# A gated delta-rule block with FFN on eight cores: 32-row blocks turned on VectorE, masks added before the exponential, K norms from turned K, whole F32 projections, Q taps on GpSimd

### What is the reference?

```python
def l2norm(x, eps=1e-06):
    return x * jax.lax.rsqrt(jnp.sum(x * x, axis=-1, keepdims=True) + eps)

# gated delta rule per head, chunks of CH = 64 (HK = HV = 16 heads, DK = DV = 128)
q = l2norm(q); k = l2norm(k); q = q * dk ** (-0.5)
v_beta = v * beta[..., None]; k_beta = k * beta[..., None]
gc = jnp.cumsum(g.reshape(b, h, n, CH), axis=-1)
decay = jnp.where(lower_incl, jnp.exp(gc[..., :, None] - gc[..., None, :]), 0.0)
Tm = -jnp.einsum('bhnik,bhnjk->bhnij', k_beta, k) * decay
Tm = jnp.where(strict_lower, Tm, 0.0)
inv = solve_triangular(eye - Tm, eye, lower=True, unit_diagonal=True)
u = inv @ v_beta;  w = inv @ (k_beta * exp(gc))
def step(S0, xs):
    attn = where(lower_incl, (q_i @ k_i.T) * dec, 0)
    v_new = u_i - w_i @ S0
    out_i = (q_i * exp(gc_i)) @ S0 + attn @ v_new
    S1 = S0 * exp(g_last) + (k_i * exp(g_last - gc_i)).T @ v_new

# attention: hidden_states (4, 256, 256)
qkvz = hidden_states @ W_qkvz            # 16 heads x (q, k, v, z) of 128
y = silu(causal depthwise conv of 4 taps over q, k, v)
beta = sigmoid(b_gate); g = -exp(A_log) * softplus(a + dt_bias)
core = chunk_gated_delta_rule(qh, kh, vh, g, beta)
core = norm_weight * rmsnorm(core) * silu(z)
attn_out = core.reshape(b, s, HV * DV) @ W_out

# ffn: weights rounded to (-1, 0, 1) * mean(|W|); E = 1024
hidden = silu(x @ wu.T) * (x @ wg.T);  ffn_out = hidden @ wd.T

x = x + layernorm(attn(layernorm(x)))
x = x + layernorm(ffn(layernorm(x)))
```

### What does the change do?

- Blocks are 32x32 instead of 16x16. Copies on GpSimd, ScalarE and VectorE gather the diagonal blocks of all 32 units into one tile (pack), one transpose of VectorE lays one block on each partition, one substitution of 62 instructions (outer-product form, its matrix in PSUM) serves all four groups, and two more transposes (flip) turn the result back; ScalarE puts the blocks in place (place, lift). Nothing of this goes through DRAM. Two levels of joins are left, on narrower operands.
- The projections are plain F32 products of the loaded weights; the high and low parts are gone. Q is projected for the core's own 128 rows and three before them, 131 columns.
- K's taps are still taken from PSUM by VectorE. V and Q are first copied from PSUM by ScalarE; V's taps then run on VectorE from SBUF, those of Q on GpSimd in seven products and sums for each pair of heads (the last pair on VectorE).
- The decay argument is one product of chosen rows of the cumulated gates with a spread copy; a second product with the identity times 2^100 adds a huge argument where the mask is to be, and one exponential makes the masked decay.
- K's squared norms are sums that ScalarE's Square accumulates over K turned by TensorE (kT, kU), in place of squares and products with ones.
- The output projection leaves the row factors out; VectorE multiplies them in while it adds the heads up (add). 30 of the matmuls that only kept TensorE busy are dropped, 36 at the end become 32, and 14 come at the start.
- The FFN runs in four chunks of 256 in place of two of 512, and VectorE adds the residual in the same instruction as the norm's factor.
- The steps of every engine are reordered: all of K first, then Q, V, Z.

```diff
-BLK = 16
+BLK = 32
...
+        gcb.1.1 gcb.2.0 gcb.2.1 gcb.3.0 gcb.3.1 gram.0.1 proj.K.6 proj.K.7 at.0 kU.1 kT.1 gram.1.0 gram.1.1
+        proj.Q.0 proj.Q.1 kT.2 kU.2 gram.2.0 gram.2.1 at.1 proj.Q.2 proj.Q.3 kT.3 kU.3 at.2 gram.3.0 gram.3.1
+        proj.Q.4 proj.Q.5 at.3 eg.0 proj.Q.6 eg.1 eg.2 proj.Q.7 proj.V.0 proj.V.1 proj.V.2 proj.V.3 proj.V.4
+        ss.Q.0 proj.V.5 proj.V.6 proj.V.7 proj.Z.0 proj.Z.1 proj.Z.2 ss.Q.1 proj.Z.3 ss.Q.2 LM.0.0 LM.0.1 kq.0
+        MY.0.0 MY.0.1 kq.1 kq.2 LM.1.0 LM.1.1 vT.0.0 vT.0.1 vT.1.0 YX.0.0 YX.0.1 LM.0.2 LM.0.3 vT.1.1 vT.2.0
+        vT.2.1 MY.0.2 MY.0.3 YX.0.2 ss.Q.3 YX.0.3 MY.1.0 MY.1.1 vT.3.0 ye.0 LM.1.2 st.0 vT.3.1 LM.1.3 MY.1.2
+        MY.1.3 kS.0 ye.1 ye.2 yo.0 st.1 ye.3 total kS.1 o.0 st.2 yo.1 eg.3 kq.3 kS.2 o.1 st.3 yo.2 oT.0 oT.1
+        kS.3 out.0.0 out.0.1 o.2 yo.3 out.1.0 o.3 oT.2 out.1.1 out.2.0 oT.3 out.2.1 out.3.0 out.3.1""",
...
+        gcb.0.1 proj.K.4 gcb.1.0 gcb.1.1 gcb.2.0 gcb.2.1 gcb.3.0 gcb.3.1 silu_set silu.K.2 silu.K.3 silu.K.4
+        proj.K.5 proj.K.6 proj.K.7 kU.1 kT.1 silu.K.5 exp_set at.0 proj.Q.0 silu_set silu.K.6 kT.2 kU.2 silu.K.7
+        exp_set at.1 silu_set silu.Q.0 kU.3 kT.3 exp_set at.2 square.Q.0 proj.Q.1 proj.Q.2 pack.3.0 pack.3.2 xp
+        proj.Q.3 proj.Q.4 at.3 eg.0 proj.Q.5 proj.Q.6 eg.1 eg.2 proj.Q.7 tap.0.7 silu_set silu.Q.1 proj.V.0
+        square.Q.1 tap.2.0 proj.V.1 tap.2.1 exp_set kroot.0 proj.V.2 proj.V.3 tap.2.2 tap.2.3 proj.V.4 tap.2.4
+        kroot.1 silu_set silu.Q.2 square.Q.2 silu.Q.3 silu.Q.4 proj.V.5 tap.2.5 square.Q.3 proj.V.6 proj.V.7
+        tap.2.6 tap.2.7 z.0 silu.Q.5 z.1 z.2 square.Q.4 square.Q.5 place.3 silu.Q.6 z.3 place.2 place.0
+        square.Q.6 silu.V.0 LM.0.0 LM.0.1 silu.V.1 lift.0 silu.V.2 lift.1 place.1 silu.V.3 MY.0.0 MY.0.1 LM.1.0
+        LM.1.1 vT.0.0 vT.0.1 silu.V.4 vT.1.0 silu.V.5 LM.0.2 LM.0.3 vT.1.1 vT.2.0 silu.Q.7 square.Q.7 vT.2.1
+        silu.V.6 MY.0.2 MY.0.3 silu.V.7 MY.1.0 MY.1.1 vT.3.0 ye.0 wsum.0 LM.1.2 st.0 LM.1.3 wsum.1 MY.1.2 MY.1.3
+        vT.3.1 ye.1 wsum.2 st.1 yo.0 ye.2 ye.3 o.0 st.2 yo.1 exp_set eg.3 o.1 st.3 oT.0 oT.1 fac.0 yo.2 fac.1
+        yo.3 o.2 fac.2 oT.2 o.3 oT.3 fac.3""",
...
+        proj.K.5 proj.K.6 knorm.1 gram.1.0 kT.1 gram.1.1 proj.K.7 kT.2 knorm.2 gram.2.0 gram.2.1 knorm.3
+        gram.3.0 gram.3.1 pack.3.1 pack.3.3 kT.3 blocks sub.0.40 ss.Q.0 sub.40.62 flip.1 flip.0 proj.V.0
+        proj.V.1 proj.V.2 proj.V.3 kq.0 ss.Q.1 ss.Q.2 kq.1 kq.2 proj.V.4 proj.V.5 YX.0.0 YX.0.1 proj.Q.7
+        proj.V.6 proj.V.7 YX.0.2 ss.Q.3 YX.0.3 kS.0 total below.0 kS.1 o.0 digits.0 below.1 kS.2 kq.3 o.1 fac.0
+        digits.1 below.2 kS.3 fac.1 digits.2 o.2 add.0.0 add.0.1 fac.2 add.1.0 o.3 add.1.1 add.2.0 fac.3 add.2.1
+        add.3.0 add.3.1""",
...
+        pack.1.0 pack.1.1 pack.1.2 pack.1.3 pack.2.0 pack.2.1 pack.2.2 pack.2.3 proj.Q.1 proj.Q.2 proj.Q.3
+        proj.Q.4 kroot.0 proj.Q.5 proj.Q.6 kroot.1 kp.0 kp.1 kp.2 kp.3""",
...
 }
...
-        xT_hi = sb("xT_hi", [P, KT, T], F32R)
-        xT_lo = sb("xT_lo", [P, KT, T], F32R)
...
         M = sb("M", [P, NG, UG, P])
-        X = sb("X", [P, 2, UG, P])
-        Y = [sb("Y0", [P, 2, UG, P]), sb("Y1", [P, 2, UG, P // 2]), sb("Y2", [P // 2, 2, UG, P // 2])]
+        X = sb("X", [P, NG, UG, P // 2])
+        Y = [sb("Y0", [P, 2, UG, P // 2]), sb("Y1", [P // 2, 2, UG, P // 2])]
...
+
+            if back > 1:
+                engine.wait_ge(taps_done[s], N_TAPS * DVE_TURNS[s].index(b) + 2 * (back - 2) + j + 1)
+            if s == Q:
+                acc, src = chan_q[:, h, :], raw(s, h)[:, TAPS - 1 - back:P + TAPS - 1 - back]
+            elif s == V:
+                acc, src = chan_v[:, h, back:], raw(s, h)[:, 0:T - back]
+            else:
+                ps = proj[PROJ.index((s, b)) % N_PROJ_BANKS]
+                acc, src = chan_k[:, h, back:], ps[:, j * T:(j + 1) * T - back]
+            engine.scalar_tensor_tensor(out=acc, in0=src, scalar=w_conv[:, s, h, TAPS - 1 - back:TAPS - back],
+                                        in1=acc, op0=ALU.mult, op1=ALU.add).then_inc(taps_done[s], 1)
...
-            def split_low(i):
-
-                slot = i % N_PIECES
-                pool.wait_ge(w_hi_ready, i + 1)
-                pool.tensor_tensor(w_lo[:, slot], w_raw[:, slot], w_hi[:, slot].bitcast(F32),
-                                   ALU.subtract).then_inc(w_split, 1)
...
+            def convolve(s, b):
+
+                at, pair = N_POOL_TAPS * POOL_TURNS[s].index(b), slice(2 * b, 2 * b + 2)
+                turn = STAGED.index((s, b))
+                acc = chan_q[:, pair, :]
+                pool.wait_ge(staged, turn + 1)
+                for back in range(TAPS):
+                    first = TAPS - 1 - back
+                    dst = shifted[:, (back + 1) % 2] if back else acc
+                    if back == 1 and at:
+                        pool.wait_ge(pool_taps, at)
+                    if back == 3:
+                        pool.wait_ge(pool_taps, at + 3)
+                    pool.tensor_tensor(dst, raw_q[:, pair, first:first + P],
+                                       w_conv[:, s, pair, first:first + 1].broadcast_to([P, 2, P]),
+                                       ALU.mult).then_inc(pool_taps, 1)
+                    if back:
+                        pool.wait_ge(pool_taps, at + 2 * back)
+                        pool.tensor_tensor(acc, acc, dst, ALU.add).then_inc(pool_taps, 1)
...
+            def pack(g, b):
+
+                at = slice(BLK * b, BLK * b + BLK)
+                pool.wait_ge(l_ready, nth("gram", g, 1))
+                pool.tensor_copy(xm[at, 1, UG * g:UG * (g + 1)], Lneg[at, g, :, at]).then_inc(gathered[0], 1)
...
+                i = PIECES.index(piece)
+                slot = i % N_PIECES
+                pe.wait_ge(piece_loaded[slot], 16 * (i // N_PIECES + 1))
+                pe.wait_ge(xnT_ready, KT)
                 if s == Z:
 
-                    ins = split_product(ps[:], [(xa[:, k, P:], w[:, slot, k, :]) for k in range(KT)
-                                                for xa, w in ((xT_lo, w_hi), (xT_hi, w_lo), (xT_hi, w_hi))])
+                    ins = summed(ps[:], [(xnT[:, k, P:], w_raw[:, slot, k, :]) for k in range(KT)])
                 else:
+
+                    first = P - TAPS + 1 if s == Q else 0
                     for j in range(2):
                         c = DH * (2 * (b % 2) + j)
-                        ins = split_product(ps[:, j * T:(j + 1) * T],
-                                            [(w[:, slot, k, c:c + DH], xa[:, k, :]) for k in range(KT)
-                                             for w, xa in ((w_lo, xT_hi), (w_hi, xT_lo), (w_hi, xT_hi))])
+                        ins = summed(ps[:, j * (T - first):(j + 1) * (T - first)],
+                                            [(w_raw[:, slot, k, c:c + DH], xnT[:, k, first:]) for k in range(KT)])
...
+            def difference(step, par, hidden):
+
+                pe.wait_ge(gc_spread, 1)
+                pe.wait_ge(fours_step, N_FOURS)
+                pe.wait_ge(rows_ready, 2 * (step[1] + 1))
+                ps = bank(step)
+                pe.matmul(ps, chosen_rows[:, NG * par + step[1]], spread[:].rearrange("p h t -> p (h t)"),
+                          start=True, stop=False)
+                pe.matmul(four(ps), huge_ident[:], hidden[:].unsqueeze(1).broadcast_to([P, HG, P]),
+                          start=False, stop=True).then_inc(work_filled, 1)
...
-                                lambda u: [(l_g[high, u, low], m_g[high, u, high])])[lv], P // 2, UG)
+                if name == "LM" and lv == 0:
+
+                    pe.wait_ge(flipped, 1)
+
+                    right = g % 2
+                    at = slice(2 * BLK * right + BLK, 2 * BLK * right + 2 * BLK)
+                    col = 2 * BLK * right
+                    units = Lneg[:, g - right:g - right + 2].rearrange("p g u t -> p (g u) t")
+                    each(step, lambda i: [(units[at, i, col:col + BLK], xm[at, 1, UG * (g - right) + i, :])], BLK,
+                         2 * UG)
...
+                elif name == "LM":
+
+                    pe.wait_ge(m_made[0], g + 1)
+                    pe.wait_ge(placed[2], 1)
+                    pe.wait_ge(placed[3], 1)
+                    each(step, lambda u: [(l_g[high, u, low], m_g[high, u, high])], P // 2, UG)
+                elif name == "MY" and lv == 0:
+
+                    pe.wait_ge(y_made[0], g - g % 2 + 2)
+                    pe.wait_ge(flipped, 2)
+                    each(step, lambda u: [(xm[:, 0, UG * g + u, :], y_g[:, u, :])], P // 2, UG)
                 elif name == "MY":
...
-                                lambda u: [(x_g[low, u, low], y_g[:, u, :])])[lv], P // 2, UG)
+                    pe.wait_ge(y_made[1], g + 1)
+                    pe.wait_ge(x_made[0], g + 1)
+                    pe.wait_ge(lifted[0], 1)
+                    pe.wait_ge(lifted[1], 1)
+                    each(step, lambda u: [(x_g[low, u, :], y_g[:, u, :])], P // 2, UG)
```

(192 more changed lines are left out.)

770 lines of the change are left out of this document (404 added, 366 removed).

### What did one profiled run look like?

How to read it: one execution, slowest core, us unless ns; L and a number is a source line. 1 busy time by engine, 2 the same in 40 slices (tenths; PEclk the granted TensorE clock), 3 DMA queues, 4 the chain that set the end, 5 groups by cost and what they waited for, 6 DMA issues and landing times.

```text
span 225.1 us, 4009 instructions; the slowest of 8 cores (215.6 to 225.1 us)
## 1 busy us (share of the span) xinstructions
PE 187.7 (83%) x1494; PEld 179.1 (80%) x1494; DVE 146.8 (65%) x348; ACT 125.6 (56%) x300; POOL 85.8 (38%) x69
## 2 busy tenths in 40 slices
PE   0149995799999771999939999979999999999881
PEld 0148995799998671999939999879999998998760
DVE  5197869979986999799999694000325599421443
ACT  2532689978989970565212586846537272342450
POOL 7592055917398671499400140520001900030000
PEclk9999998879999995599975899996799999999999
DMA  6960423403424421730006000392000000500000
GB/s 147 284 201 0 107 84 100 167 16 106 173 23 116 116 77 46 138 28 26 0 0 98 0 0 3 112 354 96 1 3 0 3 0 9 170 12 3 0 0 23
DMA packets 17363, 16.00 MB, mean 71 GB/s; under 512 B 13120, under 2 KB 14400, under 8 KB 16960
## 3 DMA queue, kind: packets, MB, share of 16 engines
q1 hardware_dynamic: 17344, 15.75, 24.7%
HBM read 14.83 MB, written 0.92 MB: 70 GB/s over the span
## 4 chain that ended last, share of the span: by engine, by line
PE 51%; DVE 26%; DMA 9%; ACT 8%; issue 4%; SPq 1%; DVEq 0%; ACTq 0%
PE work L538 23%; PE proj L502 11%; DVE prod L934 10%; DMA w_raw<-in_w_pieces 6%; PE work L623 4%; PE proj L578 4%; DVE xm L937 3%; DMA ffn_raw<-in_w_ffn 3%; PE work L545 3%; PE attn_acc L671 2%; DVE ffn_w L1111 2%; PE work L502 2%; ACT w_hi L747 1%; DVE ffn_low L1106 1%; DVE chan_k L914 1%
## 5 line engine op out<-in xcount | busy, mean ns | idle before, releaser
L408 POOL TENSOR_TENSOR w_lo<-w_raw,w_hi 128x1024 fp32r<-128x1024 f32 x16 | 38.6, 2424 | 25.2 <-ACT w_hi L747 25.1
L502 PE MATMUL proj<-xT_hi,w_lo 128*128 128x256 f32 x96 | 31.4, 327 | 8.0 <-issue 3.0
L502 PE MATMUL proj<-xT_hi,w_hi 128*128 128x256 f32 x96 | 30.0, 312 | 0.0
L502 PE MATMUL proj<-xT_lo,w_hi 128*128 128x256 f32 x96 | 29.9, 312 | 0.0
L502 PEld LDWEIGHTS proj<-xT_hi,w_lo 128*128 128x128 f32 x96 | 21.4, 222 | 9.2 <-issue 9.1
L538 PE MATMUL work<-M,Lneg 128*128 128x64 f32 (+2 forms) x192 | 20.4, 269 | 5.2 <-DVE X L1063 3.6
L538 PEld LDWEIGHTS work<-M,Lneg 128*128 128x128 f32 (+2 forms) x192 | 19.4, 183 | 5.8 <-issue 3.9
L934 DVE TENSOR_TENSOR prod<-lb,xm 128x1 f32<-128x1 f32 (+14 forms) x30 | 21.1, 705 | 1.1
L834 ACT ACTIVATE Y<-work 16x128 f32<-16x128 f32 (+2 forms) x28 | 9.6, 344 | 21.3 <-PE work L538 21.1
L502 PEld LDWEIGHTS proj<-xT_lo,w_hi 128*128 128x128 f32 x96 | 21.3, 222 | 0.0
L502 PEld LDWEIGHTS proj<-xT_hi,w_hi 128*128 128x128 f32 x96 | 21.2, 221 | 0.0
(11 more groups left out here) (166 smaller groups left out, 435.8 us busy)
## 6 DMA issues: line engine op xcount, KB each, us to landing
w_raw<-in_w_pieces SPq DMA_DIRECT2D x16, 512.0 KB, 3.9
ffn_raw<-in_w_ffn SPq DMA_DIRECT2D x3, 1024.0 KB, 9.5
w_o<-in_w_out SPq DMA_DIRECT2D x4, 512.0 KB, 7.1
x_blocks<-xm SPq DMA_DIRECT2D x4, 128.0 KB, 2.1
xc<-x_blocks SPq DMA_DIRECT2D x4, 128.0 KB, 4.4
x_sb<-in_x SPq DMA_DIRECT2D x1, 256.0 KB, 3.6
l_blocks<-Lneg SPq DMA_DIRECT2D x16, 16.0 KB, 1.7
lb<-l_blocks SPq DMA_DIRECT2D x2, 128.0 KB, 2.0
```

Of the source, the lines that this page charges most:

```text
L408: pool.tensor_tensor(w_lo[:, slot], w_raw[:, slot], w_hi[:, slot].bitcast(F32), ALU.subtract).then_inc(w_split, 1)
L502: ins = pe.matmul(ps, a, b, start=(i == 0), stop=(i == len(terms) - 1))
```

### How fast was the old version?

| | us |
|---|---|
| median of 3 runs | 221.82 (221.37 to 223.02) |
| profiled execution, span of the slowest core (core 0) | 225.1 |
| its spans on the eight cores | 215.6 to 225.1 |
| PE busy | 187.7 (83%) |
| DVE busy | 146.8 (65%) |
| ACT busy | 125.6 (56%) |
| POOL busy | 85.8 (38%) |
| chain that ended last | PE 51%, DVE 26%, DMA 9%, ACT 8%, issue 4% |

### What did the forecast say?

K's work on VectorE and ScalarE, then the substitution, turns and placing were to last until 100 us, and VectorE (57 us) beside TensorE (62 us) until 163 us; 163 + 17 + 1 = 181 us, range 169 to 198.

### Did it help?

Run time went down by 19.3%.

| | before | after |
|---|---|---|
| median, us | 222.42 (221.37 to 223.4, 4 runs) | 179.86 (179.34 to 180.65, 4 runs) |
| ratio, 95% interval | 1 | 0.807 (0.8016 to 0.8125) |
| profiled execution, span of the slowest core | 225.1 | 177.6 |
| PE busy, us | 187.7 | 157.1 |
| DVE busy, us | 146.8 | 127.8 |

The account below looks back on a forecast made before the run.

Parts of the forecast that it names:

- Joins and idle matmuls: On TensorE: fewer, narrower joins take off some 30 us, K's norms and 30 idle matmuls about 9 us more.
- Start of the substitution: After K's taps and grams: grams end near 62 us, and the one substitution starts at 66 us.
- the squares of K with their accumulator reads: On ScalarE ahead of the substitution: 32 squares with accumulator reads of 0.21 us, 16 us of its 48.
- VectorE's forecast of 42 us: Ahead of the substitution: K's taps 23 us, gram scalings 11 us and small work 8 us.
- The substitution, 30 us forecast: On VectorE from 66 us: 62 operations over 2 x 5456 elements, 27 us, plus about 3 for slow ones.
- the allowance for slow steps: Within the substitution: about 3 us for slow operations like the 2.15 us row.
- Everything behind it: From 100 us to attention's end near 163 us: VectorE some 57 us, TensorE about 62 us.
- The projections behind the substitution: V, Q and Z projections hide behind the substitution; projections in all stay near 40 us of TensorE.
- The front: From the start through K's work and the substitution: turns and placing end at 100 us.
- the middle: From the end of placing at 100 us to the end of the attention near 163 us.
- the tail: From the attention's end to the kernel's end: 17 us, 18 us before.
- The way to slower: GpSimd's Q taps slow substitution steps, table loads delay its start, V's taps follow serially: about 226 us; slower 0.04.

### Why was the prediction right in its time and wrong in parts of its sum?

**The main cause.** The gain of 42.6 us has no single part that carries it. The largest share, about 26 us, lies in the new arrangement: the order of steps together with the copies out of PSUM, the norms of K, the Q taps on GpSimd, the output sums, and the blocks' way to and from the substitution. It is what is left when the two other parts are taken out, and it was not taken apart further. Plain F32 projections put alone into the kernel before gave 10 us (213.64 against 223.84). Leaving the substitution and the joins out took 27 us off the kernel before and 14.5 us off the changed one, so their rebuild is worth about 13 us. The kernel before with both (F32 projections, no substitution and no joins) took 192.59 us, the changed kernel without substitution and joins 166.19 us, and between these lie the 26 us. (Along this path F32 projections give 4 us, 196.48 to 192.59, the arrangement 26 and the rebuilt substitution and joins 13; with F32 at its 10 us alone, the arrangement is left with 20.) In these two kernels all projections have started by 84 instead of 115 us, and the last group's first product with V is copied at 120 instead of 142 us. The old kernel in this comparison still spread its inverted blocks out, 6.8 us on its chain, so what the new way of the blocks saves is in the 26 us as well. In one trial the arrangement also leaned on the F32 projections: with the high and low parts put back, the changed kernel took 217.8 and 220.8 us, 0.978 of the kernel before. That trial had two slots for the high parts in place of four and the places of its new steps in the lists were not tuned, so how much of the arrangement would survive beside the splits stays open.

**Joins and idle matmuls, 39 us of TensorE.** The prediction took 30 us off for fewer and narrower joins (512 records at 0.12 us, some 60 us, to 384 at 0.07) and 9 us for norms and idle matmuls. TensorE's busy time fell by 30.6 us (187.7 to 157.1). Added up by their lines, the joins took 52 us before and 25 us after, so 27 us went: the mechanism held. The idle matmuls gave nothing back. They were 66 records and 8.5 us before and are 60 records and 9.3 us after, since the 14 F32 ones at the start are 28 records of 5.2 us. As a reason for the gain the 39 us were too large: with substitution and joins left out of both kernels, 30 of the 43 us were still there.

**Start of the substitution, 66 us forecast, 56.3 measured.** The prediction gave ScalarE 48 us of work from 11 us on, which put the end of K's products near 62 us; their last scaling started at 52.0 us. The term that was mis-sized is the squares of K with their accumulator reads, 16 us for 32 pairs. It charged a square and its read one after the other, 0.5 us a pair. In the trace the read runs under the next square, and eight pairs take 2.16 us on the chain, 0.27 us a pair:

```profile
47.33 2.16 ACT lb L978 x16
```

All 32 pairs stand ahead of that last scaling and take about 8.6 us at this rate, 7 us less than forecast. The eight table loads ahead of it, 1.28 us each, came to 10.3 us, close to the 11 us forecast. The window up to there in the changed kernel (us, busy us of PE, PEld, DVE, ACT and POOL with instructions, PEclk, DMA share, GB/s):

```profile
10.00:52.00 42.00, 34.83 (x215) 29.73 (x213) 33.48 (x105) 37.03 (x113) 15.56 (x30) 1.00 0.38 115
```

ScalarE had 37.0 us of work ahead of that point, 11 less than forecast. VectorE's forecast of 42 us was also too high as work (33.5 us busy), and came out as time only with its waits.

**The substitution, 30 us forecast, 23.3 measured.** Both the price of an element and the allowance for slow steps were too high. A product of up to 256 elements took at most 0.42 us, not 0.5, and none was held up. In the kernel before, a product of 36 elements took 2.21 us. The lines of its VectorE and GpSimd timelines (start us, us):

```profile
75.22 2.21 DVE L934 TENSOR_TENSOR prod<-lb,xm 128x36 f32<-128x36 f32 x1
```

```profile
74.95 2.40 POOL L408 TENSOR_TENSOR w_lo<-w_raw,w_hi 128x1024 fp32r<-128x1024 f32 x1 [0.87 <-ACT w_hi L747]
```

The product starts 0.27 us after GpSimd's low part and ends 0.08 us after it. It read two tiles of SBUF. In the changed kernel the matrix of the substitution lies in PSUM, so its products read one tile of SBUF, and beside 19 of 20 us of GpSimd work their maximum is 0.42 us. GpSimd works on Q's taps there, in pieces of 0.6 to 0.7 us, but the 2.4 us subtraction itself holds no such product either. The changed kernel with the high and low parts put back ran it beside the substitution:

```profile
86.72 2.36 POOL L499 TENSOR_TENSOR w_lo<-w_raw,w_hi 128x1024 fp32r<-128x1024 f32 x1
```

```profile
88.31 0.42 DVE L1131 TENSOR_TENSOR prod<-lb,pair 128x256 f32<-128x256 f32 x1
```

In the same kernel a tap of V, which reads two tiles of SBUF, took up to 2.60 us where its median is 0.48. The Trainium skill, "SBUF — State Buffer", section "SBUF: two separate sides", has a rule for this: a VectorE operation with two SBUF inputs and a GpSimd operation that reads SBUF use one pair of ports, and the second waits until the first is done. By that rule these rows agree, and so do V's taps, which now read two tiles of SBUF (maximum 1.49 us beside GpSimd's scaling of K, against 0.48 us at most for K's taps, which read PSUM), and the GpSimd scaling itself, 4.59 us once where 1.27 us is its usual time.

**Everything behind it, 63 us forecast to the end of the attention, 76.7 measured.** This step failed the other way. It took the larger of two sums, 57 us for VectorE and 62 for TensorE. TensorE's was the term that was too small (us, busy us as above):

```profile
83.40:160.10 76.70, 72.53 (x723) 67.59 (x724) 53.62 (x117) 51.24 (x133) 13.64 (x8) 0.84 0.18 56
```

TensorE was busy for 72.5 us and VectorE for 53.6 us. Some 5 us of the difference are the granted clock, for which the prediction had no term: the same 311 matmul records behind V's taps (transposes, joins and states) took 34.2 us on the slowest core, at a clock of 0.78, and 28.5 us on another core of the same execution, at 0.95. Idle matmuls put into TensorE's waits raised the mean from 80 to 140 us from 0.80 to 0.86, and the time stayed at 180.3 to 180.5 us; but on the slowest core the clock stayed at 0.50 from 116 to 124 us, and V's taps ended 2.7 us later. So that trial shows that this remedy does not pay, not that the clock costs nothing. The rest is waiting from engine to engine. On the chain, VectorE's V taps and masks stand from 83.4 to 104.8 us, with 3.7 us of TensorE's products of K and Q between, TensorE's transposes, joins and states from 105.5 to 139.7 us, and mostly VectorE's rounding of the FFN weights and its output sums from there to 160.1 us.

**The projections behind the substitution.** The prediction let the V, Q and Z projections hide behind the substitution. They did, but they and the work around them are as long as it is: with 60 of its 62 steps left out the changed kernel took 178.43 us, about 2 us less. The substitution's length was not what set the end in that order of steps.

**The sum.** The front ended 16.6 us early (83.4 instead of 100 us), the middle took 13.7 us longer, and the tail came out as forecast (17.5 us against 17, and 1.7 us from the span to the device time against 1). The forecast of 181 us against 179.86 us measured owes about 14 us to two errors of opposite sign, which is luck. The direction did not depend on them.

**The way to slower.** It had GpSimd's Q taps slow each of the 62 steps to about 1 us. They did not; with GpSimd busy all the time the steps took 0.19 to 0.43 us. The start, which it put at 85 us, came at 56.3 us. Putting Q's taps back on VectorE made the kernel 10 us slower. In every kernel here that has these steps their matrix lies in PSUM; none had it in SBUF, so what that would cost is not shown.

### What carries over to other kernels?

When several engines are near full in the same stretch, the chain of waits names only one of them: leaving out 60 of 62 substitution steps, which the chain showed as 12% of the span, gained 2 us; TensorE, ScalarE and GpSimd were each busy for 21 to 23 of 24 us beside them, and VectorE's fixed order left 11 us of the freed time idle. Before you price a part by the chain, look at the busy times of the other engines in that window. Test a part in both kernels: taking the weight splits off ScalarE and GpSimd gave 10 us in the old order, and putting them back into the new one, untuned, cost 38 us. When you forecast a stretch by its busiest engine, add a term for the clock and for the waits: TensorE's 62 us became 72.5 us busy in 76.7 us. And when two instructions of one engine alternate, read their price from the spacing on the chain, not from the sum of their durations.

### What did the runs show of the hardware beyond that?

- One F32 product of 256 columns and 128 rows costs TensorE about a fifth more than the three fp32r products of high and low parts that it replaces: in the kernel before 24 fp32r records took 2.96 us, 0.123 us each, so 0.37 us for three; with plain F32 projections and no inversion 32 records (16 products) took 7.14 us, 0.45 us for a product.
- VectorE's transpose of 128x1024 F32 elements in 32x32 blocks took 2.08 us from SBUF and 1.96 and 1.89 us from PSUM. The Trainium skill, "VectorE: DVE Perf Modes", section "The three transpose paths", says that this transpose works on 32x32 blocks only; the change takes its block size of 32 for that reason, as far as the code shows, and no run here tried another.
- With the splits put back, where the engines wait for each other in short turns, TensorE also had less of its clock: the mean from 60 to 100 us was 0.67 with TensorE busy 28.6 of 40 us, where the changed kernel had 0.91 with 36.3 us busy.
